# Cross-attention scores on two 64-row halves in a decoder layer, with joined self-attention scores and reordered queues

**Profile.** One profiled execution on the slowest core, in us unless ns is written; L12 is line 12 of the kernel. 1 busy time (PEld: TensorE's weight loads), 2 busy tenths in 40 slices (PEclk: granted clock), 3 DMA queues, 4 the chain that ended last, 5 costly groups with the idle time before them and its releaser, 6 DMA issues.

```text
span 86.4 us, 1941 instructions; the slowest of 8 cores (86.2 to 86.4 us)
## 1 busy us (share of the span) xinstructions
PE 74.5 (86%) x728; PEld 52.3 (60%) x728; DVE 57.6 (67%) x142; ACT 40.9 (47%) x83; POOL 36.4 (42%) x58
## 2 busy tenths in 40 slices
PE   2997979999999997999988999994889999999300
PEld 1333545485338664557947857652589999999200
DVE  2599989975156596553888696979666633368860
ACT  2302386362589388576425617265632954750000
POOL 5998013020964223530552223231462196569040
PEclk9999999999999999999999999999999999999985
DMA  1889989999993012313100000000000000000122
GB/s 13 254 185 320 290 98 242 260 287 313 320 284 115 0 40 44 72 21 62 33 8 0 0 0 0 11 0 0 0 8 0 0 0 0 0 0 0 61 92 90
DMA packets 7112, 7.62 MB, mean 88 GB/s; under 512 B 3392, under 2 KB 5824, under 8 KB 7104
## 3 DMA queue, kind: packets, MB, share of 16 engines
q1 hardware_dynamic: 6816, 6.98, 30.3%
q10 hardware_dynamic: 288, 0.52, 1.9%
HBM read 5.90 MB, written 0.52 MB: 74 GB/s over the span
## 4 chain that ended last, share of the span: by engine, by line
PE 69%; DVE 14%; ACT 6%; issue 5%; POOL 1%; POOLq 1%; ACTq 0%; DVEq 0%
PE ps L1051 13%; DVE k_spread L577 8%; PE ps L1067 7%; PE ps L917 6%; PE ps L993 5%; PE ps L886 4%; PE ps L935 4%; PE ps L971 4%; PE ps L1008 4%; PE ps L964 4%; PE ps L956 4%; PE ps L902 2%; ACT e L342 2%; PE ps L1025 2%; PE ps L1015 2%
## 5 line engine op out<-in xcount | busy, mean ns | idle before, releaser
L496 POOL TENSOR_TENSOR rstd<-ve,minus_half 128x1 f32<-128x1 f32 x12 | 6.6, 550 | 12.1 <-DVE ve L663 12.1
L342 ACT ACTIVATE e<-ps 128x1024 f32<-128x1024 f32 x8 | 8.2, 1025 | 5.2 <-PE ps L917 5.0
L202 POOL TENSOR_TENSOR hid_lo<-hid,hid_hi 128x512 fp32r<-128x512 f32 x6 | 7.7, 1296 | 5.2 <-ACT hid_hi L408 5.2
L886 PE MATMUL ps<-wqkv,x_in 128*128 128x512 f32 x16 | 8.1, 620 | 0.1
L577 DVE MEMSET k_spread<- 128x8192 f32 x1 | 6.9, 6885 | 1.6 <-issue 1.6
L741 DVE SCALAR_TENSOR_TENSOR hid<-ps,silu 128x512 f32<-128x512 f32 x6 | 4.1, 690 | 5.7 <-ACT silu L403 4.6
L667 DVE TENSOR_SCALAR x_tok<-x_tok,mv,rstd 128x256 f32<-128x256 f32 x12 | 5.3, 439 | 2.3 <-POOL rstd L496 2.0
L1051 PE MATMUL ps<-x_hi,wgate 128*128 128x256 f32 x24 | 6.1, 289 | 0.5 <-issue 0.5
L657 DVE BATCH_NORM_STATS2 st<-x_tok 128x6 f32<-128x256 f32 x12 | 5.0, 424 | 2.2 <-POOL x_tok L196 2.1
L182 POOL TENSOR_TENSOR y_along<-v_one,y_dot 128x256 f32<-128x256 f32 x4 | 2.5, 620 | 9.2 <-DVE y_dot L647 9.2
L917 PE MATMUL ps<-q_m,k_t 32*128 32x256 f32 x64 | 5.7, 426 | 0.7 <-ACT k_t L327 0.3
(11 more groups left out here) (108 smaller groups left out, 191.5 us busy)
## 6 DMA issues: line engine op xcount, KB each, us to landing
igate<-in_w_gate SPq DMA_DIRECT2D x1, 768.0 KB, 8.3
iup<-in_w_up SPq DMA_DIRECT2D x1, 768.0 KB, 10.2
idown<-in_w_down SPq DMA_DIRECT2D x1, 768.0 KB, 12.8
v_spread<-v_rows SPq DMA_DIRECT2D x16, 34.0 KB, 2.0
wqkv<-in_w_qkv ACTq DMA_DIRECT2D x2, 256.0 KB, 4.4
x_in<-in_x_feat SPq DMA_DIRECT2D x4, 128.0 KB, 4.9
wxkv<-in_w_kv SPq DMA_DIRECT2D x1, 512.0 KB, 6.6
ctx_in<-in_ctx_feat SPq DMA_DIRECT2D x4, 128.0 KB, 6.1
```

What stands on the lines that cost most here:

```text
L202: eng.tensor_tensor(hid_lo[:, k, :, :, :].rearrange("p j t k -> p (j t k)"), hid[:, k % 2, :], f32(hid_hi[:, k, :, :, :].rearrange("p j t ...
L342: act.activation(e[:, t % 2, c, :, :], ps[:, 0:ROWS, c * D:(c + 1) * D], ACT.Exp, scale=SCORE_SCALE / 4)\
L496: pool.tensor_tensor(rstd[n - 1][:, t:t + 1], ve[n - 1][:, t:t + 1], minus_half[:, :], ALU.pow).then_inc(sem(f"rstd{n}"), 1)
L886: i = pe.matmul(ps[:, QK_BANK[t], :], x_in[:, t, c, :], wqkv[:, c, 0:2 * D], start=c == 0, stop=c == C - 1)
```

**Timings so far.**

| What | Value |
|---|---|
| median time of 3 runs | 89.52 us (88.97 to 89.71) |
| profiled execution: time, and span of its slowest core | 89.53 us, 86.4 us |
| spans of the eight cores | 86.2 to 86.4 us |
| TensorE busy | 74.5 us (86%) |
| VectorE busy | 57.6 us (67%) |
| ScalarE busy | 40.9 us (47%) |
| GpSimd busy | 36.4 us (42%) |
| share of the chain that ended last: TensorE, VectorE, ScalarE | 69%, 14%, 6% |

**Computes.**

```python
# x, ctx: (32, 128, 256) f32; H = 16 heads of 16; every _layernorm is without weights
def self_attn(x):                       # q, k, v = heads of x @ w_qkv.T
    q, k = _rms_norm(q), _rms_norm(k)
    y = softmax(q @ k.T * 16 ** -0.5) @ v
    Vn = v / max(norm(v), 1e-12)
    y = y - sum(y * Vn) * Vn            # along the head's features
    return y @ w_proj.T

def cross_attn(x, ctx):                 # q = x @ Wq.T + bq; k, v from ctx with bk, bv
    # block-diagonal: each block of 8 positions attends to the same 8 positions of ctx
    return softmax(q_block @ k_block.T / 4) @ v_block

def ffn(x):                             # int32 weights / 127, 256 -> 768 -> 256
    return (silu(x @ wg.T) * (x @ wu.T)) @ wd.T

x = _layernorm(x + self_attn(x))
x = _layernorm(x + cross_attn(x, ctx))
x = _layernorm(x + ffn(x))
```

**Modification.**

- `wqkv` is loaded in two halves by feature group c (all of q, k, v), one on each DMA queue, ahead of `x_in` of tile 1; the first tile's q, k and v products go by these halves. The order of the bias loads against the context loads is the same in both kernels.
- `k_spread` has four head slots instead of eight, since a product now contracts over 64 rows; it is cleared in two pieces, `v_spread` as well. Cross scores lie in two banks, one for each row half. The bank tables change with it.
- The self-attention scores of a tile are one step of both halves c, waiting for both exps of the tile before.
- The masked odd queries (`copy_odd`) move from VectorE to ScalarE; the addition of attended values moves from GpSimd to VectorE.
- The order of steps changes in every queue; `down(1, 0)` goes behind the last gate and up products.

```diff
-X_BANK = (4, 5, 0, 1)
-GATE_BANK = (2, 4)
-UP_BANK = (3, 5)
-DOWN_BANK = (6, 7, 6, 7)
+X_BANK = (4, 5, 6, 7)
+SCORE_BANK = (2, 0, 2, 0)
+P_BANK = (4, 5, 4, 5)
+X2_BANK = (6, 7, 4, 5)
+GATE_BANK = (2, 0)
+UP_BANK = (3, 1)
+DOWN_BANK = X2_BANK
...
-        mask_k = place("mask_k", [P, H, STRIP], BF16)
+        mask_k = place("mask_k", [P, H // 2, STRIP], BF16)
-        warm = place("warm", [P, WARM_COLS], F16)
+        warm = place("warm", [P, P], F16)
-        k_spread = place("k_spread", [P, C, H // C, NT * P], F32)
+        k_spread = place("k_spread", [P, C, HG, NT * P], F32)
...
-            def load_values_weights():
-                sp.dma_start(wqkv[:, :, 2 * D:3 * D], w_qkv[:, :, 2 * D:3 * D]).then_inc(sem("wv"), 16)
+            def load_qkv_weights(c):
+                sp.dma_start(wqkv[:, c, :], w_qkv[:, c, :]).then_inc(sem(f"wqkv{c}"), 16)
...
-                    sp.dma_start(k_spread[rows, :, h, :], k_feat[rows, :, :, :].rearrange("p c t k -> p c (t k)"))\
+                    sp.dma_start(k_spread[rows, :, h % HG, :], k_feat[rows, :, :, :].rearrange("p c t k -> p c (t k)"))\
...
             load_x(0)
+            load_qkv_weights(1)
             load_x(1)
-            load_values_weights()
...
+            def copy_odd(t):
+                act.wait_ge(sem("qk_turned"), t + 1)
+                if t >= 2:
+                    act.wait_ge(sem("scores_done"), t - 1)
+                act.activation(q_m[:, t % 2, :, 1, :], ps[:, QK_BANK[t], 0:D].rearrange("p (c t) -> p c t", c=C), ACT.Copy,
+                               scale=parity[:, 1:2]).then_inc(sem("q_odd"), 1)
+
             def exps(t, c):
-                act.wait_ge(sem("scores_done"), C * t + c + 1)
+                act.wait_ge(sem("scores_done"), t + 1)
...
-            def clear_keys():
-                dve.memset(k_spread[:, :, :, :].rearrange("p c h t -> p (c h t)"), 0.0).then_inc(sem("k_zero"), 1)
+            def clear_keys(n):
+                dve.memset(k_spread[:, n, :, :].rearrange("p h t -> p (h t)"), 0.0).then_inc(sem("k_zero"), 1)
...
-            def scores(t, c):
-                if t == 0 and c == 0:
+            def scores(t):
+                if t == 0:
                     pe.wait_ge(sem("v_out"), NT)
                     pe.wait_ge(sem("v_squares"), NT)
                 else:
-                    pe.wait_ge(sem("exp_done"), C * t + c)
...
+                    pe.wait_ge(sem("exp_done"), C * t)
...
+                for c in range(C):
+                    for r in range(ROWS):
+                        rows = slice(32 * r, 32 * (r + 1))
+                        i = pe.matmul(ps[:, r, c * D:(c + 1) * D], k_t[rows, t % 2, c, :],
+                                      q_m[rows, t % 2, c, :, :].rearrange("p a t -> p (a t)"), start=True, stop=True)
                 i.then_inc(sem("scores_done"), 1)
...
                 if t == 0:
                     pe.wait_ge(sem("k_spread"), NKEYS)
                     pe.wait_ge(sem("mask"), 2)
+                    pe.wait_ge(sem("exp_done"), C * NT)
+                if t >= 2:
+                    pe.wait_ge(sem("s_sub"), t - 1)
                 pe.wait_ge(sem("q_feat"), C * (t + 1))
-                for g in range(G):
-                    pe.matmul(ps[STRIP * g:STRIP * (g + 1), X_BANK[t], :], mask_q[:, :], mask_k[:, :, :].rearrange("p h k -> p (h k)"),
+                halves = [(r, slice(HALF * r, HALF * (r + 1)), g, slice(STRIP * g, STRIP * (g + 1))) for r in range(2) for g in range(G)]
+                for r, rows, g, strip in halves:
+                    pe.matmul(ps[strip, SCORE_BANK[t] + r, 0:D], mask_q[rows, :], mask_k[rows, :, :].rearrange("p h k -> p (h k)"),
                               start=True, stop=False)
                 for c in range(C):
-                    for g in range(G):
-                        strip = slice(STRIP * g, STRIP * (g + 1))
-                        i = pe.matmul(ps[strip, X_BANK[t], c * D:(c + 1) * D], q_feat[:, t % 2, c, strip],
-                                      k_spread[:, c, :, t * P + STRIP * g:t * P + STRIP * (g + 1)], start=False, stop=c == C - 1)
+                    for r, rows, g, strip in halves:
+                        i = pe.matmul(ps[strip, SCORE_BANK[t] + r, c * P:(c + 1) * P], q_feat[rows, t % 2, c, strip],
+                                      k_spread[rows, c, :, t * P + STRIP * g:t * P + STRIP * (g + 1)], start=False, stop=c == C - 1)
```

More of the change, by code:

```diff
@@ L242, in spread_keys @@
                     sp.wait_ge(sem(f"k_feat{c}"), 1)
-                sp.wait_ge(sem("k_zero"), 1)
-                for h in range(H // C):
+                sp.wait_ge(sem("k_zero"), 2)
+                for h in range(P // DH):
                     rows = slice(DH * h, DH * (h + 1))
-                    sp.dma_start(k_spread[rows, :, h, :], k_feat[rows, :, :, :].rearrange("p c t k -> p c (t k)"))\
+                    sp.dma_start(k_spread[rows, :, h % HG, :], k_feat[rows, :, :, :].rearrange("p c t k -> p c (t k)"))\
                         .then_inc(sem("k_spread"), 16)
@@ L286, in _, with load_qkv_weights @@
         def _(act):
-            def load_queries_keys_weights():
-                for c in range(C):
-                    act.dma_start(wqkv[:, c, 0:2 * D], w_qkv[:, c, 0:2 * D]).then_inc(sem(f"wqk{c}"), 16)
+            def load_qkv_weights(c):
+                act.dma_start(wqkv[:, c, :], w_qkv[:, c, :]).then_inc(sem(f"wqkv{c}"), 16)
             def logs_and_exps():
@@ L421, in _ @@
+            copy_keys(0)
             copy_values(2)
-            log_mean(1)
-            copy_even(0)
+            copy_values(3)
             exp_root(1)
-            copy_keys(0)
+            copy_odd(0)
             square_values(2)
             key_feat(0)
-            copy_keys(1)
[L429 to L435, removed]
+            square_values(3)
@@ L436, in _ @@
+            square(2)
+            exps(0, 0)
+            log_mean(2)
+            copy_odd(1)
+            copy_even(1)
+            exps(0, 1)
+            copy_keys(1)
             exp_root(2)
+            copy_strips(0)
+            exps(1, 0)
+            exps(1, 1)
             square(3)
-            exps(1, 0)
-            copy_strips(0)
+            copy_keys(2)
+            copy_odd(2)
+            copy_even(2)
             log_mean(3)
             exp_root(3)
-            exps(1, 1)
@@ L443, in _ @@
-            copy_even(2)
-            copy_keys(2)
+            copy_strips(1)
+            y_feat(0)
+            exps(2, 0)
+            exps(2, 1)
             copy_even(3)
+            copy_odd(3)
             copy_keys(3)
[L447 to L450, removed]
+            copy_strips(2)
+            y_feat(1)
+            x1_feat(0)
             exps(3, 0)
-            y_feat(1)
-            copy_strips(2)
             exps(3, 1)
-            x1_feat(0)
+            query_feat(0)
@@ L501, in constants @@
                 pool.memset(parity_rows[:, :], 1.0).then_inc(sem("consts"), 1)
-                pool.memset(block_q[:, :], 1.0).then_inc(sem("consts"), 1)
+                pool.memset(block_q[:, :], 0.0).then_inc(sem("consts"), 1)
                 pool.wait_ge(sem("consts"), 3)
@@ L523, in constants, with clear_values @@
                 pool.wait_ge(sem("consts"), 7)
-                pool.tensor_copy(mask_k[:, :, :], block_k[:, :].unsqueeze(1).to_broadcast([P, H, STRIP])).then_inc(sem("mask"), 1)
-            def clear_values():
-                pool.memset(v_spread[:, :, :, :, :].rearrange("p t g a d -> p (t g a d)"), 0.0).then_inc(sem("v_zero"), 1)
+                pool.tensor_copy(mask_k[:, :, :], block_k[:, :].unsqueeze(1).to_broadcast([P, H // 2, STRIP])).then_inc(sem("mask"), 1)
+            def clear_values(n):
+                pool.memset(v_spread[:, 2 * n:2 * n + 2, :, :, :].rearrange("p t g a d -> p (t g a d)"), 0.0).then_inc(sem("v_zero"), 1)
             constants()
-            clear_values()
+            for n in range(2):
+                clear_values(n)
+            weights_float(pool, 0)
             value_unit(pool, 0)
             value_unit(pool, 1)
-            value_unit(pool, 2)
-            weights_float(pool, 0)
-            value_unit(pool, 3)
             weights_float(pool, 1)
-            weights_float(pool, 2)
             along(pool, 0)
             share(pool, 0)
+            value_unit(pool, 2)
             along(pool, 1)
+            value_unit(pool, 3)
             share(pool, 1)
@@ L758, in _ @@
             warm_tile()
-            clear_keys()
+            for n in range(C):
+                clear_keys(n)
             parities()
+            sum_values(0)
             sum_squares(0)
-            sum_values(0)
             newton(0)
-            invert_values(0)
             normalise(0)
@@ L820, in _ @@
             spread1(3)
-            block_max(1)
-            below_max(1)
-            norm1(3)
             block_sums(0)
             block_mean(0)
+            add_attended(dve, 0)
+            norm1(3)
             statistics2(0)
+            block_sums(1)
```

(124 more changed lines are left out.)

165 lines of the change are left out of this document (78 added, 87 removed).

**Estimate beforehand.** TensorE's in-order queue was taken as the bound, standing on other engines' chains at the opening and the step into the FFN; 89.5 - 1.8 - 1.1 + 0.5 - 0.2 = 86.9 us, range 84.6 to 89.2.

**Outcome.** The edit saved 3.4% of the run time.

The changed kernel takes 86.53 us (median of 4 runs, 85.88 to 87.40) against 89.47 us before: a ratio of 0.9655, with a 95% interval of 0.962 to 0.969. 86.9 us was forecast, with a range of 84.6 to 89.2.

What follows compares the result with a forecast made beforehand.

Steps and rivals of the forecast that it cites:

- The opening: Start to TensorE's first transposes: halved cleared tile frees VectorE near 6.6, sum starts about 2.2 us sooner; 1.8 us counted.
- The cross scores: Cross-attention masks and scores: 64-row halves take 0.75 us a tile instead of 1.19; about 1.1 of 1.8 us counts.
- The self-attention stage: Self scores wait for both exps of the last tile, and ScalarE also takes the odd queries: 0.5 us lost.
- The FFN: Gate, up and down products: same matmuls as before, no change counted except for the reordered down products.
- The end: Last down products: their reordering may give 0.2 us.
- The attended add on VectorE: Adds work where VectorE is 79% busy but removes a trip to GpSimd; counted as nothing.
- The feared way out: Joined scores serialise 1.3 us of matmuls with 2.05 us of exps a tile; with fuller VectorE, about 3 us back: 89.9 us.

**Why the prediction came out right in its sum and wrong in its steps.**

The main cause of the 3.4% is that TensorE's queue from the first transposes to the FFN became shorter: by 4.02 us up to the first cross scores and by 1.42 us from there to the first gate and up product. Of these 5.4 us, 0.86 are a v product that moved ahead of the first mark, so about 4.6 us are a gain. 1.4 us of it are shown to be the cross scores on half rows: with them on 128 rows again the second of these stretches took 19.1 us on all eight cores instead of 17.7. Of the other 3.2 us, 2.7 belong to the self-attention stage (a transpose step of 0.44 us moved out of it into the cross-attention stage), and they come from joined scores and the new order together.

The traces say what those 2.7 us are made of. TensorE's idle time fell from 1.11 to 0.62 us. The scores fell from 5.17 to 4.31 us. The remaining 1.4 us or so are the same products in less time, where the new order puts like steps side by side: q and k products 3.82 to 3.54, weighted values 4.42 to 4.12, projection 2.09 to 1.76, context values 3.74 to 3.54. The kernel before with joined scores and nothing else took 1.2 us off TensorE's work in this stage, but added 1.0 us of waits and had a ratio of 0.994 (0.989 to 0.999); so joining alone is not enough. The changed kernel with the scores in halves, a step or two between them, had a ratio of 1.061 (1.052 to 1.071); another placing of halves was not tried. With the copies of the odd queries back on VectorE the kernel took 91.7 us, but one of them came late there, so what the copies' move is worth stays open, and so does the new order taken alone.

**The opening, forecast at -1.8 us, failed.** The step was that VectorE, freed of half of its memset, would sum the first squares about 2.2 us sooner, less 0.4 for the larger pieces and TensorE's other products. It took over the time at which the squares were ready (7.98 us) from the old loads. VectorE was indeed free early, at 5.3 us, but on the slowest core the squares ended at 11.89. Two things made them late there. TensorE's first product started at 6.65 us instead of 4.93, when its weights had landed; the data ahead of q and k of tile 0 are now 768 KB in two halves instead of 512. And from there to the squares it took 4.65 us instead of 2.45: the v product and its squares stand ahead of them, and the first products ran at about half their rate (2.04 us for two instructions that take 1.10 on other cores). The prediction has no term for the latter, and it is the larger part of the loss: a core with data as late but products at full rate reached the first transposes at 13.74 us, the three with slow products at 14.99 to 15.15, against 13.18 before. So the opening cost the metric 1.95 us (about 1.1 if the v product now done earlier is allowed for). With the loads and first products as before, the latest core reached that point at 14.23 us and the ratio was 0.956 (0.950 to 0.962) instead of 0.9655 (0.962 to 0.969). The memset had also made all cores alike; without it the slowest one counts.

**The cross scores were right.** Mask and scores were forecast at 0.75 us a tile; they take 0.72 (2.88 us in four), from 1.20. 1.1 us was to reach the end and 1.41 did: with 128 rows again TensorE worked 1.88 us more and idled 0.42 us less. That a wait takes back a part was right, and the part is 0.4 us; that it is the latency of softmax no run isolates. The Trainium skill ("TensorEngine Tiling (Array Packing)", Theoretical Speedup) allows up to twofold for a contraction of 64 or less; the trace shows 4.79 to 2.88 us, a factor of 1.66, masks included.

**The self-attention stage, forecast at +0.5 us, had the wrong sign.** The prediction said that a tile's scores now wait for both exps of the last tile, as if the halves had overlapped with them, and charged the odd queries on ScalarE with it. In the kernel before each half already waited for the exp just before it, its own tile's for the second half. So the serial chain was there, with two waits a tile instead of one and 1.29 us of scores instead of 1.08. Its chain that ended last shows it for tile 2 and the first half of tile 3:

```profile
33.45 1.03 ACT e L342
...
34.53 0.76 PE ps L917 x8
...
35.31 1.03 ACT e L342
...
36.39 0.71 PE ps L917 x8
```

With halves in the new order, a step or two between them, these waits were 0.42 to 1.60 us each. The Trainium skill ("TensorEngine Tiling (Array Packing)", Key Properties) says that changing the tiling mode drains TensorE. The trace agrees as far as it goes: halves between 128-row steps took 5.29 us instead of 4.30 for the same products, and the q and k products beside them 3.80 instead of 3.55.

**The FFN, counted as unchanged but for the order, lost 1.77 us.** Its products take the same time (gate and up 11.46 and 11.49 us, down 5.84 in both). But GpSimd's 1.46 us conversion of the down weights now meets VectorE's last two scalings of layer norm 2, which take 2.04 us instead of 0.93, and TensorE is idle for 1.27 us. With the conversion earlier they took 0.93 us, the idle time was 0.16, and the stretch took 18.2 instead of 19.4 us; but there the conversion delayed layer norm 1, and the kernel took 87.4 us in all. The other 0.5 us lie in the transposes of the last two tiles: 0.82 us of TensorE in two pairs, each up to its full end, instead of 0.35 us up to the start of the next product. With the conversion earlier they still took 0.81; what separates them there is not isolated. The Trainium skill ("GPSIMD Engine Reference", Specifications) says that GpSimd shares its SBUF interfaces with VectorE; the 2.04 us beside the conversion and the 0.93 without it agree.

**The end, forecast at -0.2 us, gave -0.88.** All of the third tile's down products now end before the fourth's last ones, so VectorE has finished the former's residual and statistics when the last arrive. No run isolates this. The attended add on VectorE, counted as nothing, was not isolated either; VectorE is busy for 6.55 of the 7 us ahead of the step into the FFN.

**The feared way out** was 3 us given back by serialised joined scores. It did not happen; joined alone in the old order they gave back 1.0 us in waits for 1.2 us of TensorE work saved.

Misses of -1.8 against +1.95, +0.5 against -4.02 (like for like +1.1 and -2.7), 0 against +1.77 and -0.2 against -0.88 cancelled. That the total came out at 86.5 with 86.9 forecast is luck for the greater part.

**What to carry to other kernels.**

When an operation that blocks an engine is shortened, look at when its inputs arrive in the new kernel, on every core: a block can hide late data, slow first products and a spread over the cores, and these then set the time. Before counting a merged step as more serial, write down what each of the split steps waited for; if they shared a bank, merging can remove waits; here the gain was kept only with an order that fills the remaining ones. Work that is moved to a seemingly idle engine should be checked against what its neighbour does in memory at that time.

**What the runs showed of the hardware.**

- A 1536-column conversion on GpSimd (1.46 us) beside two 256-column scalings on VectorE made those take 2.04 us instead of 0.93; the second ended 0.15 us behind the conversion.
- Sixty-four-row halves on four column strips ran side by side: 32 instructions of 128 columns took 0.53 us in the chain, where 16 of 256 columns had taken 0.86.
- The first fp32 products of an execution took 1.10 us for two instructions of 512 columns on some cores and 2.04 us on others, at a granted clock of 1.00 in both. The doubled time came after an idle stretch of 1.93 us on core 1, but not after one of 1.91 us on core 6. The three cores where the product behind it was slow too (1.06 us instead of 0.59) reached the first transposes at 14.99 to 15.15 us, all others at 12.58 to 13.74. What decides it is open.
